# Routing the tokens of a mixture of experts: six row blocks handled in the second layer, sums made by accumulating products

## The edit

- The rows of the first six blocks (`EARLY`) get their expert, their place in the expert's own order and their one-hot row while the second layer still runs; the other four follow after the last logits.
- Running counts are made on TensorE, by products of the one-hot with a triangle or with ones that accumulate in PSUM, in place of additions on VectorE; the sum over experts takes three doubling steps.
- A row's place is its rank within its expert plus the slot where the expert begins. The one-hot rows for the list of row numbers, and the numbers, are in 16-bit floats; the weights have products of their own, later, with a 32-bit copy of the one-hot rows made by ScalarE.
- The first slot is always expert 0, so its weights are loaded before routing, from ScalarE's queue. The down weights (`w3all`) are loaded in four parts in place of two, the last two parts within the expert stage. Each store of normalised rows is split in two, 112 and 13 rows.
- The order in which ScalarE puts away turned blocks 7, 8 and 9 changes.

```diff
+        rhot16 = at("rhot16", [128, BLK, 128], FP16, O_V + 30464)
...
-        W3_PARTS = ((0, 2), (2, NE))
+        SLOTS_D, EXPERTS, SHIFTED, WEIGHTS = range(1, 5)
+        EARLY = 6
+        W3_PARTS = ((0, 2), (2, 4), (4, 6), (6, NE))
...
             norm2(BLK - 2)
+            put_norm2(BLK - 3)
             act.wait_ge(s_htl, 2 * BLK)
-            for i, (e0, e1) in enumerate(W3_PARTS):
+            def load_down(i):
+                e0, e1 = W3_PARTS[i]
                 act.dma_start(w3all[:, e0:e1], w3[e0:e1].rearrange("e (k p) h -> p e k h", p=128)).then_inc(s_f3r[i], 16)
+
+            load_down(0)
+            act.wait_ge(s_o2, 2 * BLK)
+            for w, c in ((w1, 0), (w2, FH)):
+                act.dma_start(w12raw[0][:, :, c:c + FH], w[0:1].rearrange("a (k p) h -> p (a k) h", p=128)).then_inc(s_fr[0], 16)
+            put_norm2(BLK - 2)
             norm2(BLK - 1)
-            for b in range(BLK - 3, BLK):
-                put_norm2(b)
-            act.wait_ge(s_route, SHIFTED)
-            nc.scalar.activation(sume[0:P], sume[0:P], ACT.Exp).then_inc(s_se, 1)
+            put_norm2(BLK - 1)
...
+            def row_places(h, b0, b1):
+                act.wait_ge(s_rh, h + 1)
+                nc.scalar.activation(rhot[0:P, b0:b1], rhot16[0:P, b0:b1], ACT.Copy).then_inc(s_rf, 1)
+
+            load_down(1)
+            row_places(0, 0, EARLY)
             expert_parts(0, 0, 0)
+            row_places(1, EARLY, BLK)
+            act.wait_ge(s_route, SHIFTED)
+            nc.scalar.activation(sume[0:P], sume[0:P], ACT.Exp).then_inc(s_se, 1)
             rows_parts(0, 0)
...
-            for u in range(2):
-                load_up(u, u, again=False)
+            load_up(1, 1, again=False)
...
             expert_turn(1, 1, 0)
+            load_down(2)
             for u in range(2):
                 expert_turn(2 + u, u, 1)
+            load_down(3)
...
+            def logits_of(b0, b1):
+                return bank(7 if b0 < EARLY else 4)[0:P, NE * b0:NE * b1].rearrange("p (b e) -> p b e", e=NE)
+
+            def surplus(b0, b1):
+                return nc.vector.tensor_tensor(sume[0:P, b0:b1], logits_of(b0, b1), best[0:P, b0:b1].unsqueeze(2).to_broadcast([P, b1 - b0, NE]),
+                                               ALU.subtract)
+
+            def choose(b0, b1):
+
+                grid = [P, b1 - b0, NE]
+                dve.wait_ge(s_lg, b1)
+                logits = logits_of(b0, b1)
+                chain(nc.vector.reduce_max(best[0:P, b0:b1], logits, X_AXIS))
+                chain(nc.vector.tensor_tensor(score[0:P, b0:b1], logits, best[0:P, b0:b1].unsqueeze(2).to_broadcast(grid), ALU.is_equal))
+                chain(nc.vector.tensor_tensor(score[0:P, b0:b1], score[0:P, b0:b1], down[0:P].unsqueeze(1).to_broadcast(grid), ALU.mult))
+                chain(nc.vector.reduce_max(top[0:P, b0:b1], score[0:P, b0:b1], X_AXIS))
+                nc.vector.tensor_tensor(hot[0:P, b0:b1], score[0:P, b0:b1], top[0:P, b0:b1].unsqueeze(2).to_broadcast(grid), ALU.is_equal)\
+                    .then_inc(s_hot, 1)
+
+            def place(b0, b1, where):
+
+                n = b1 - b0
+                chain(nc.vector.tensor_tensor(score[0:P, b0:b1], where.rearrange("p (b e) -> p b e", e=NE), hot[0:P, b0:b1], ALU.mult))
+                chain(nc.vector.reduce_sum(rank[0:P, b0:b1], score[0:P, b0:b1], X_AXIS))
+                chain(nc.vector.tensor_tensor(cmpk[0:P, b0:b1], rank[0:P, b0:b1].unsqueeze(2).to_broadcast([P, n, BLK - 1]),
+                                              k128[0:P, 1:BLK].unsqueeze(1).to_broadcast([P, n, BLK - 1]), ALU.is_ge))
+                chain(nc.vector.reduce_sum(full[0:P, b0:b1], cmpk[0:P, b0:b1], X_AXIS))
+                chain(nc.vector.scalar_tensor_tensor(out=rank[0:P, b0:b1], in0=full[0:P, b0:b1], scalar=128.0, in1=rank[0:P, b0:b1],
+                                                     op0=ALU.mult, op1=ALU.subtract))
+                nc.vector.tensor_tensor(rhot16[0:P, b0:b1], minus[0:P].unsqueeze(1).to_broadcast([P, n, 128]),
+                                        rank[0:P, b0:b1].unsqueeze(2).to_broadcast([P, n, 128]), ALU.is_equal).then_inc(s_rh, 1)
+
+            def early_blocks():
+                dve.wait_ge(s_rk, 1)
+                surplus(0, EARLY)
+                place(0, EARLY, bank(7)[0:P, 128:128 + NE * EARLY])
+
             def route():
                 grid = [P, BLK, NE]
...
+                every = [P, BLK, SB]
+                dve.wait_ge(s_rk, 2)
+
+                total = bank(0)[0:P, NE * BLK:NE * BLK + NE]
+                chain(nc.vector.tensor_tensor(cmpe[0:P], total.unsqueeze(2).to_broadcast([P, NE, BLK]),
+                                              k128[0:P, 0:BLK].unsqueeze(1).to_broadcast([P, NE, BLK]), ALU.is_gt))
+                chain(nc.vector.reduce_sum(sums[0:P, 0, 5:5 + NE], cmpe[0:P], X_AXIS))
+                for i in range(3):
+                    by = 1 << i
+                    chain(nc.vector.tensor_tensor(sums[0:P, i + 1, 4:4 + NE], sums[0:P, i, 4:4 + NE], sums[0:P, i, 4 - by:4 - by + NE], ALU.add))
+
+                place(EARLY, BLK, bank(0)[0:P, NE * EARLY:NE * BLK])
+                chain(nc.vector.tensor_tensor(score[0:P], hot[0:P], begins.unsqueeze(1).to_broadcast(grid), ALU.mult))
+                chain(nc.vector.reduce_sum(quo[0:P], score[0:P], X_AXIS))
+                chain(nc.vector.tensor_tensor(quo[0:P], quo[0:P], full[0:P], ALU.add))
+                chain(nc.vector.tensor_tensor(qslot[0:P], upto[0:P].unsqueeze(1).to_broadcast(every), quo[0:P].unsqueeze(2).to_broadcast(every),
+                                              ALU.is_equal))
+                nc.vector.tensor_tensor(qtok[0:P], qslot[0:P], tokid[0:P].unsqueeze(2).to_broadcast(every), ALU.mult).then_inc(s_route, 1)
+
+                chain(nc.vector.tensor_tensor(cmpb[:], upto[0:1].unsqueeze(2).to_broadcast([1, SB, NE - 1]),
+                                              begins[0:1, 1:NE].unsqueeze(1).to_broadcast([1, SB, NE - 1]), ALU.is_ge))
+                chain(nc.vector.reduce_sum(expf[:], cmpb[:], X_AXIS))
+                nc.vector.tensor_copy(expi[:], expf[:]).then_inc(s_route, 1)
+                surplus(EARLY, BLK).then_inc(s_route, 1)
+
+                dve.wait_ge(s_tt, 1)
+                nc.vector.tensor_scalar(tok[:], bank(6)[:, 0:SB], -1.0, 0.0, ALU.add, ALU.max).then_inc(s_tok, 1)
+
+                chain(nc.vector.tensor_scalar(lost[:], bank(6)[:, 0:SB], 0.0, float(4 * N), ALU.is_equal, ALU.mult))
+                nc.vector.scalar_tensor_tensor(out=home[:], in0=bank(6)[:, 0:SB], scalar=-1.0, in1=lost[:], op0=ALU.add, op1=ALU.add)\
+                    .then_inc(s_tok, 1)
                 dve.wait_ge(s_se, 1)
                 chain(nc.vector.reduce_sum(prob[0:P], sume[0:P], X_AXIS))
                 chain(nc.vector.reciprocal(prob[0:P], prob[0:P]))
...
+                nc.vector.tensor_tensor(qprob[0:P], qslot[0:P], prob[0:P].unsqueeze(2).to_broadcast(every), ALU.mult).then_inc(s_route, 1)
...
+                if n == 2 * BLK - 1:
+                    choose(0, EARLY)
+                if n == 2 * BLK:
+                    early_blocks()
+            choose(EARLY, BLK)
             route()
...
-                where = bank(4)[0:P, NE * b:NE * b + NE]
+                where = bank(7 if b < EARLY else 4)[0:P, NE * b:NE * b + NE]
...
+            def count(chosen, b0, b1, column=0, earlier=ones16, start=False):
+
+                return nc.tensor.matmul(bank(7 if column else 0)[0:P, column + NE * b0:column + NE * b1].rearrange("p (b e) -> p b e", e=NE), earlier[0:P, 0:P], chosen,
+                                        start=start, stop=False, skip_group_check=True)
 
...
+                if b == BLK - 1:
+                    pe.wait_ge(s_hot, 1)
+                    count(hot[0:P, 0:EARLY], 0, EARLY, 128, earlier=tri16, start=True)
+                    for i in range(1, EARLY):
+                        ins = count(hot[0:P, 0:EARLY - i], i, EARLY, 128)
+                    ins.then_inc(s_rk, 1)
                 second_layer(BLK + b, b % 2, 1)
-            for b in range(BLK - 2, BLK):
-                turn_norm2(b)
-                router(b - 1)
+            turn_norm2(BLK - 2)
+            router(BLK - 3)
+            pe.wait_ge(s_r2, 2 * BLK - 1)
+            for b in range(EARLY):
+                count(hot[0:P, b:b + 1].to_broadcast([P, BLK - EARLY + 1, NE]), EARLY, BLK + 1, start=(b == 0))
+            router(BLK - 2)
+            turn_norm2(BLK - 1)
             router(BLK - 1)
-            pe.wait_ge(s_route, ONE_HOT)
-            hot = onehot[0:P].rearrange("p b e -> p (b e)")
-            nc.tensor.matmul(bank(5)[0:P, 0:BLK * NE], tri[0:P, 0:P], hot, start=True, stop=True)
-            nc.tensor.matmul(bank(6)[0:P, 0:BLK * NE], ones[0:P, 0:P], hot, start=True, stop=True).then_inc(s_rk, 1)
+            pe.sem_inc(s_gl, 1)
+            pe.sem_inc(s_up, 2)
+            pe.sem_inc(s_y, 2)
+            pe.wait_ge(s_hot, 2)
```

(88 more changed lines are left out.)

## The program it belongs to

```python
x = x + gnn(xn, ...) + mix(xn[None], ...)[0]       # xn = layernorm(x)
x = x + ffn(layernorm(x)[None], router_w, router_b, w1, w2, w3)[0]

def ffn(hidden_states, router_w, router_b, w1, w2, w3):      # hidden 768, expert hidden 256
    route = softmax(hidden_states @ router_w + router_b, axis=2)
    max_prob = max(route, axis=2).reshape(-1, 1)
    max_ind = argmax(route, axis=2).reshape(-1)
    x = hidden_states.reshape(-1, 768)
    out = zeros_like(x)
    for e in range(8):
        mask = (max_ind == e)[:, None]
        xe = where(mask, x, 0.0)
        oe = silu(xe @ w1[e]) * (xe @ w2[e]) @ w3[e]
        out = out + where(mask, oe, 0.0)
    return out.astype(bfloat16) * max_prob
```

## The kernel as it stood

| what | before |
|---|---|
| median of 3 runs | 1302.85 us (1301.61 to 1304.14) |
| the profiled execution's own time | 1304.84 us |
| its span in the profile | 1303.1 us |
| TensorE busy in the span | 1173.7 us (90%) |
| VectorE busy | 694.3 us (53%) |
| ScalarE busy | 545.1 us (42%) |
| GpSimd busy | 135.9 us (10%) |
| chain that ended last: TensorE | 79% |
| the same: VectorE | 7% |
| the same: DMA | 3% |

### Profiler output for the unedited kernel

How to read it: one execution, slowest core, us unless ns; L and a number is a source line. 1 busy time by engine, 2 the same in 40 slices (tenths; PEclk the granted TensorE clock), 3 DMA queues, 4 the chain that set the end, 5 groups by cost and what they waited for, 6 DMA issues and landing times.

```text
span 1303.1 us, 20391 instructions
## 1 busy us (share of the span) xinstructions
PE 1173.7 (90%) x6820; PEld 960.7 (74%) x6820; DVE 694.3 (53%) x1311; ACT 545.1 (42%) x1168; POOL 135.9 (10%) x76
## 2 busy tenths in 40 slices
PE   1499999999999998998889999799989999569996
PEld 1387878788787886655638888688879999557674
DVE  5846354544536247887895676501114355446663
ACT  1334343425234345888883423022223222146763
POOL 1002020200102020000001221000000000014442
PEclk9699999999999999999999999899989999679998
DMA  6151010010100021121031311012111043777992
GB/s 169 61 212 37 1 36 0 3 33 0 37 0 0 1 73 68 33 70 65 25 111 51 113 59 39 24 62 81 65 46 50 30 124 93 280 264 235 278 295 39
DMA packets 83406, 106.28 MB, mean 82 GB/s; under 512 B 5086, under 2 KB 72050, under 8 KB 83097
## 3 DMA queue, kind: packets, MB, share of 16 engines
q1 hardware_dynamic: 76369, 80.92, 19.8%
q0 software_dynamic: 3808, 10.53, 3.1%
q10 hardware_dynamic: 3176, 14.13, 2.8%
HBM read 82.53 MB, written 25.88 MB: 83 GB/s over the span
## 4 chain that ended last, share of the span: by engine, by line
PE 79%; DVE 7%; issue 4%; ACT 4%; DMA 3%; SPq 1%; ACTq 1%; DVEq 0%; POOL 0%; POOLq 0%
PE PS L1549 16%; PE PS L1774 11%; PE PS L1812 10%; PE PS L1792 9%; PE PS L1755 5%; PE PS L1737 5%; PE PS L1626 4%; PE PS L1874 4%; PE PS L1576 3%; PE PS L1599 2%; PE PS L1893 2%; PE PS L1616 2%; DMA w12raw<-in_L_ffn_w_dram 2%; DVE qbias L1274 1%; PE PS L1828 1%
## 5 line engine op out<-in xcount | busy, mean ns | idle before, releaser
L1549 PE MATMUL PS<-XTh,wh 128*128 128x512 f32 (+1 forms) x324 | 121.3, 374 | 3.3 <-DVE wl L1122 3.3
L1362 DVE TENSOR_SCALAR ohk<-plus,ekey 128x500 bf16<-128x500 f16 x350 | 107.3, 344 | 25.9 <-PE PS L1755 18.6
L1549 PE MATMUL PS<-XTl,wh 128*128 128x512 f32 (+1 forms) x324 | 119.6, 369 | 0.0
L1549 PE MATMUL PS<-XTh,wl 128*128 128x512 f32 (+1 forms) x324 | 119.4, 368 | 0.0
L1755 PE MATMUL PS<-ohk,ohl 128*128 128x500 bf16 x350 | 88.0, 381 | 8.4 <-ACT ohl L891 3.9
L1812 PE MATMUL PS<-w2h,hth 128*125 128x384 f32 x240 | 83.0, 346 | 4.8 <-DVE htl L1409 4.8
L1812 PE MATMUL PS<-w2l,hth 128*125 128x384 f32 x240 | 82.0, 342 | 0.0
L1812 PE MATMUL PS<-w2h,htl 128*125 128x384 f32 x240 | 81.9, 341 | 0.0
L1452 DVE TENSOR_TENSOR w12l<-w12raw,w12h 128x1536 fp32r<-128x1536 f32 x34 | 58.2, 1754 | 39.1 <-ACT w12h L959 39.1
L1755 PEld LDWEIGHTS PS<-ohk,ohl 128*128 128x128 bf16 x350 | 34.1, 97 | 59.9 <-DVE ohk L1362 35.6
L891 ACT ACTIVATE ohl<-dist,ones 128x128 bf16<-128x128 bf16 x200 | 69.7, 393 | 20.0 <-PE PS L1755 18.8
(11 more groups left out here) (310 smaller groups left out, 2692.6 us busy)
## 6 DMA issues: line engine op xcount, KB each, us to landing
w12raw<-in_L_ffn_w_dram SPq DMA_DIRECT2D x34, 768.0 KB, 6.8
w1raw<-in_L_gnn_W_dram SPq DMA_DIRECT2D x12, 384.0 KB, 3.7
w2raw<-in_L_gnn_W_dram SPq DMA_DIRECT2D x8, 576.0 KB, 4.8
w3all<-in_L_ffn_w_dram ACTq DMA_DIRECT2D x1, 4608.0 KB, 27.9
xt_scratch<-XTh ACTq DMA_DIRECT2D x1, 3750.0 KB, 12.5
xt_scratch<-XTl ACTq DMA_DIRECT2D x1, 3750.0 KB, 21.2
res_scratch<-rows SPq DMA_DIRECT2D x10, 375.0 KB
msg<-in_x_dram SPq DMA_DIRECT2D x6, 625.0 KB
```

The source lines that it names most:

```text
L1362: nc.vector.tensor_scalar(ohk[:, u, :], plus[:, 0:BLK * DB], ekey[:, bass.ds(tile + u, 1)], float(-BLK * DB * b), ALU.subtract, ALU.is_equ ...
L1549: ins = nc.tensor.matmul(where[:, 0:c1 - c0], w[:, n, k, :], xt[:, k, c0:c1], start=(k == 0 and w is wh and xt is XTh), stop=(k == K - 1 a ...
```

## A guess before measuring

The prediction took a chain of small steps between TensorE and VectorE to bound the kernel where the change acts. Gains of 10.5 and 1.5 us, less 1.5 in the expert stage, gave 1292 us (1286.5 to 1297.5).

## On the chip

Run time went down by 0.58%.

| what | before | after |
|---|---|---|
| median | 1302.85 us (1301.61 to 1304.83, 5 runs) | 1295.59 us (1294.38 to 1297.38, 5 runs) |
| ratio of after to before | | 0.9942, 95% interval 0.9927 to 0.9956 |
| the profiled execution: time, span | 1304.84, 1303.1 us | 1294.38, 1291.4 us |

The change gains 7.26 us. The two profiled executions lie 11.7 us apart in span: that of before is the slowest of its five, that of after the fastest. A second series measured 1295.94 us after (9 runs, 1295.0 to 1300.2) against 1303.57 us before (24 runs, 1297.97 to 1307.85).

A forecast was written before the change was run, and what follows sets the result against it.

The forecast's parts named there:

- 10.5 us on the way to the token list: From the last logits to the token list: 7.5 us in place of 18, about 10.5 us gained.
- 1.5 in the router: Router: normalised block 7 put away earlier, no idle 2.51 us; less new second-layer count products, 1.5 us gained.
- 1.5 in the expert stage: Expert stage: two quarters of the down weights move in and the weight loads' lead shrinks; 1.5 us taken off.
- way to slower: Expert stage: weight loads behind the down weights late in several turns, stalls of 14 us, 1305.5 us; slower had chance 0.03.
- Choosing: Small steps after the last logits that choose: some 1.2 us.
- counts: Count steps on the way from the last logits to the token list: 0.8 us.
- the way to the slots: Small steps leading to the slots, before the slot products: 4.3 us.
- the slot products: Slot products in half the instructions and 16 bits: 1.2 us in place of 4.48.
- 17 steps of near 0.25 us: About 17 small steps remain in the chain, each near 0.25 us, estimated from one carry addition's 0.19 us.
- the gather would start 12 sooner: Gather, which can start only once the token list is written: starts some 12 us sooner; not all reaches the end.

## Review

### Why the prediction was right in sign and range, and 3.6 us too low

The forecast was 1292 us (1286.5 to 1297.5), 10.9 us faster; measured were 1295.59 and 7.26 us. Its terms (10.5 us on the way to the token list, 1.5 in the router, less 1.5 in the expert stage) add up to 10.5 us or 1292.35. Its way to slower, stalls of 14 us for 1305.5, is not their exact sum: 14 us more make 1306.4.

**The main cause.** The expert stage, the last 150 us, begins about 11.5 us earlier (first expert product at 1141.50 and 1142.13 us in two profiles after, 1153.28 before), because the list of row numbers is ready 13.2 us earlier and the weights of the first slot are there by then. With 60 small additions put ahead of the list, which held it back by 13.06 us, the time rose by 10.48 us to 1306.42, no faster than before the change, though the weights of the first slot were still early. With those weights loaded only once the experts are known, and the list early, it was 1301.38 us, 0.97 us below the kernel before beside it. The stage starts at the later of the two: early weights alone moved its start by 0.8 us, the early list alone by 5.35, both by 11.2 to 11.8. What reaches the end is less, by the loss told below.

**The chain to the list: right.** The forecast was 7.5 us from the last logits to the token list in place of 18; measured were 7.0 (1123.2 to 1130.2 us). Choosing took 1.1 us (forecast 1.2), counts 0.8 (0.8), the way to the slots 4.3 (4.3), the slot products 0.7 (1.2). The 17 steps of near 0.25 us that it named cover the way to the slots alone (16 steps in the trace). The router ended 2.3 us sooner, where 1.5 was forecast, after the extra counts (0.44 and 0.46 us). So the list came 13.3 us sooner; the forecast said the gather would start 12 sooner.

**The loss within the expert stage: this term was mis-sized.** The forecast took 1.5 us off because the two moved quarters of the down weights and a shorter lead of the loads would press on DMA engines that were already busy for 0.93 of the time. With those parts loaded ahead of the routing the kernel took 1291.99 us (four runs, 1287.74 to 1293.94), against 1295.94 with them inside (nine runs, 1295.0 to 1300.2): by the medians they cost about 4 us. A second count agrees. In six series of timings, of the changed kernel and of altered ones that have the parts inside, the time gained on the kernel before fell 2.6 to 4.7 us short of what the start of the stage gained in the profile (11.15 us at the start and 7.63 at the end in the second series of the changed kernel); with the parts ahead it fell 1.1 us short (12.67 and 11.58). The DMA share early in the stage was 1.02 with them and 0.84 without; two loads of up weights in turn held ScalarE for 3.68 and 2.31 us, the sixth turn took 11.23 us in place of 7.59, and the next ran partly at the lower clock, matmuls of 0.63 us in place of 0.39. The forecast read the DMA share of a late window as an average, and did not ask which load would land late beside the down weights. Late loads were also its strongest way to slower, as stalls of 14 us in several turns; the turn that grew most grew by 3.6 us. In the Trainium skill, "DMA: Bandwidth & Descriptors", section "Issuing engines are not separate DMA queues", transfers issued from ScalarE and from SyncE run on the same 16 DMA engines and interleave. The trace agrees: the down weights come from ScalarE's queue, and it is SyncE's load that is late.

**What the forecast left out.** Its sum followed the list and the gather only and took the first slot's weights for granted. Before the change these were issued at 1135.03 us and had landed at 1142.14, 7.6 us before the gathered rows were turned at 1149.72:

```profile
1142.14 2.86 ACT L959 ACTIVATE w12h<-w12raw 128x1536 fp32r<-128x1536 f32 x2 [15.24 <-DMA w12raw<-in_L_ffn_w_dram]
```

Once the list is 13 us earlier they are the last to arrive, as the run that loaded them late shows: the rows were turned at 1139.67 us, the weights landed at 1142.00, and the first expert product started at 1147.93. That the first slot is always expert 0, so that its weights can be loaded early, is what lets the shorter chain count in full, worth 5.4 us here (6.7 by the gains over the kernel before, since the two were timed on different chips). The gather itself took 1.6 us longer, beside the second slot's load, which the sum did not have either. So the small error of the total is in part luck: a list earlier than forecast (by 1.3 us) paid for most of the slower gather, and the early weights, for which the sum had no term, kept the start from slipping.

**What the words of the change put first was worth the least.** With two row blocks routed in the second layer in place of six the time was 1295.54 us (0.9952 of the kernel before, against 0.9947): a chain longer by 1.3 us, and no difference that five runs can resolve. Sums by products and 16-bit slots apply to all blocks and shorten the chain whatever the split. With only the operands of the token list's products put back to 32 bits the kernel took 1298.62 us, 2.7 more, though the products took 4 us longer: part of it was given back by a gather that ran later than the load of the second slot's weights and was quicker.

**What stays open.** Down weights ahead of the routing were timed in four executions, whose interval against before (0.9885 to 0.9949) overlaps that of the changed kernel (0.9929 to 0.9966). None of the four is as slow as the fastest of the 14 timed executions of the changed kernel (1294.38 us), so the direction is clear, but the 4 us are uncertain by about as much. The starts of the stage are from one profile each, and the last router product before them starts anywhere from 1119.15 to 1120.96 us in the profiles of the changed and altered kernels. The early weights in the kernel before, alone, were not tried; the run with the late list has the moved down weights as well. No run took back the new order of putting away the turned blocks or the split store alone, so the router's 2.3 us are not divided among them.

### What to carry to other kernels

A stage that needs two things begins at the later of them: before you shorten the way to one, read from the trace how far ahead of it the other lands (7.6 us here), for a gain beyond that does not count in full unless the other is made earlier too. Where transfers are moved into a stage, look at the DMA share of the turns that they enter and ask which other load will land late beside them: here 1.02 went with late loads and 0.84 without, while 0.94 late in the stage left TensorE busy for all of 20 us. In a serial chain of small steps count the steps, since fewer elements in each save little: eight row blocks in place of four made the chain 1.3 us longer.

### What the runs showed of the hardware

Small chained steps on VectorE cost little more when they hold more: busy 0.19 us with 32 elements a partition, 0.23 with 64 and 0.24 with 80 (the choice and count steps of the runs with six and two early blocks). From the start of one to the start of the next it is 0.22, 0.26 and 0.27 us, and 0.21 with 10 elements (60 chained additions in 12.38 us). Wide steps do scale: the one-hot rows took 0.69 us with 512 elements and 1.22 with 1024.

At a granted clock of 0.50, the lower of TensorE's two levels (1.2 GHz), ten 16-bit slot products took 0.44 us, and the 32-bit ones, as twenty instructions, 4.42 to 4.48, ten times as long. The loading of weights goes on during nearly all of it (4.34 of 4.42 us in the second profile of the changed kernel). Its rows there (instructions, busy us, mean ns, idle before; the second line counts only the seven loads that fall into the window asked for):

```profile
L1929 PEld LDWEIGHTS PS<-qtok,rhot 125*128 125x128 f16 x10 | 0.3, 105 | 4.5 <-DVE qtok L1225 4.5
...
```

```profile
L1934 PEld LDWEIGHTS PS<-qprob,rhot 125*128 125x128 f32 x7 | 1.6, 326 | 1.7 <-issue 1.7
```

A 32-bit load takes 326 ns and there are two for each product; a 16-bit one takes 105 ns. Loads overlap one another in both kinds: twenty of 326 ns would be 6.5 us in a row, ten of 105 ns 1.05. In the Trainium skill, "TensorE: Matmul & The Clock Gate", section "Weight-path perf modes — Fast Weight Load (FWL) and DoubleRow", weights of 128 columns that are not 32-bit are loaded by a faster path. The trace agrees in direction (105 ns against 326), and shows that the count of instructions halves too.
